# A two-way LSTM: TensorE products of 64 columns with 32 stationary columns instead of 128 with 16

### Which function is being tuned?

```python
def step(carry, xt):
    h, c = carry
    zg = xt @ Wi + h @ Wh + b
    i, f, g, o = jnp.split(zg, 4, axis=-1)
    c = jax.nn.sigmoid(f) * c + jax.nn.sigmoid(i) * jnp.tanh(g)
    h = jax.nn.sigmoid(o) * jnp.tanh(c)
    return ((h, c), h)
```

### Which lines change?

Each quarter of the weights is taken in four parts of 64 columns instead of two of 128. The stationary window has 32 columns instead of 16, so the four parts fill all 32 rows of a strip, and a block of state takes 56 columns of `l_state` instead of 24. A step and direction has 256 products of 64 columns instead of 128 of 128, the block transpose and the seeding of the bank cover 64 columns instead of 128, and the host's order of the weights and biases follows. The projections in DRAM have rows of 64 values instead of 128, and the loads of `l_xin` are twice as many at half the size.

```diff
-HALVES = 2
+HALVES = 4
 ROWS = 2 * EXPERTS
 QUARTER = GATES // 4
 COLS = QUARTER // HALVES
 AHEAD = 32
-STATE = 208
+STRIDE = ROWS * (2 * HALVES - 1)
+STATE = 9 * STRIDE
...
-                            at = (e * KT + k) * 24 + ROWS * (1 - half)
+                            at = (e * KT + k) * STRIDE + ROWS * (HALVES - 1 - half)
                             for j in range(4):
                                 first = j * QUARTER + half * COLS
                                 last = nc.tensor.matmul(c.psum[32 * j:32 * j + ROWS * HALVES, d, 0:COLS],
...
                 def columns(d, part):
-                    at = ROWS + EXPERTS * part
-                    return state[:, d, at:at + 196].rearrange("p (e x) -> p e x", x=49)[:, :, 0:48:24].rearrange("p e k -> p k e")
+                    at = ROWS * (HALVES - 1) + EXPERTS * part
+                    return state[:, d, at:at + EXPERTS * (2 * STRIDE + 1)].rearrange("p (e x) -> p e x", x=2 * STRIDE + 1)[
+                        :, :, 0:2 * STRIDE:STRIDE].rearrange("p e k -> p k e")
...
                 def rows(d, part):
-                    if HALVES == 1:
-                        return turned[:, d, :].rearrange("p (k g r) -> p g k r", k=KT, r=32)[:, :, :, EXPERTS * part:EXPERTS * (part + 1)]
-                    return turned[:, d, :].rearrange("p (g r) -> p g r", r=32)[:, :, 0:KT * ROWS].rearrange(
-                        "p g (k r) -> p g k r", r=ROWS)[:, :, :, EXPERTS * part:EXPERTS * (part + 1)]
+                    return turned[:, d, :].rearrange("p (g q r) -> p g q r", q=HALVES, r=ROWS)[:, :, :, EXPERTS * part:EXPERTS * (part + 1)]
...
-                            nc.vector.tensor_tensor(z[:, d, :].rearrange("p (g k e) -> p g k e", g=4, e=EXPERTS), rows(d, 0), rows(d, 1),
+                            nc.vector.tensor_tensor(z[:, d, :].rearrange("p (g q e) -> p g q e", q=HALVES, e=EXPERTS), rows(d, 0), rows(d, 1),
                                                     ALU.add).then_inc(sems["summed"][d], 1)
...
-            w = w.reshape(EXPERTS, KT, P, 4, KT, 4, 32).transpose(0, 1, 2, 5, 4, 3, 6)
-            o[l + "lstm_" + kind + way] = w.transpose(0, 2, 1, 3, 4, 5, 6).reshape(EXPERTS, P, KT, GATES)
+            w = w.reshape(EXPERTS, KT, P, 2, 2, KT, 4, 32).transpose(0, 2, 1, 6, 4, 5, 3, 7)
+            o[l + "lstm_" + kind + way] = w.reshape(EXPERTS, P, KT, GATES)
```

More of the change, by code:

```diff
@@ L1614, in lay_out @@
             w = v[l + "lstm_" + kind + way].reshape(EXPERTS, KT, P, 4, W)[:, :, :, order]
-            w = w.reshape(EXPERTS, KT, P, 4, KT, 4, 32).transpose(0, 1, 2, 5, 4, 3, 6)
-            o[l + "lstm_" + kind + way] = w.transpose(0, 2, 1, 3, 4, 5, 6).reshape(EXPERTS, P, KT, GATES)
+            w = w.reshape(EXPERTS, KT, P, 2, 2, KT, 4, 32).transpose(0, 2, 1, 6, 4, 5, 3, 7)
+            o[l + "lstm_" + kind + way] = w.reshape(EXPERTS, P, KT, GATES)
         b = v[l + "lstm_b_" + way].reshape(EXPERTS, 4, W)[:, order]
-        o[l + "lstm_b_" + way] = b.reshape(EXPERTS, 4, KT, 4, 32).transpose(0, 3, 2, 1, 4).reshape(EXPERTS, GATES)
+        o[l + "lstm_b_" + way] = b.reshape(EXPERTS, 2, 2, KT, 4, 32).transpose(0, 4, 2, 3, 1, 5).reshape(EXPERTS, GATES)
     return {n: np.ascontiguousarray(x) for n, x in o.items()}
```

### Where does the old version spend its time?

One profiled execution on the slowest core, in us unless ns is written; L12 is line 12 of the kernel. 1 busy time (PEld: TensorE's weight loads), 2 busy tenths in 40 slices (PEclk: granted clock), 3 DMA queues, 4 the chain that ended last, 5 costly groups with the idle time before them and its releaser, 6 DMA issues. The chain is left out here.

```text
span 15359.1 us, 1234531 instructions
## 1 busy us (share of the span) xinstructions
PE 13390.0 (87%) x551472; PEld 9604.6 (63%) x551472; DVE 10389.7 (68%) x42306; ACT 5778.6 (38%) x21940; POOL 943.3 (6%) x4275
## 2 busy tenths in 40 slices
PE   6999599797997978999999999999999999999965
PEld 5556322223223227888888888888888888888832
DVE  4885695793966946666666666666666666666612
ACT  3224284482762832333333333333333333333321
POOL 0000000000000000010010010100101001010000
PEclk8998799898998989999999999999999999999988
DMA  0000101102002020000000000000000000000011
GB/s 5 17 20 1 22 1 47 30 1 71 6 17 60 1 76 13 10 9 8 10 11 10 7 11 10 11 8 8 11 10 11 7 10 11 10 10 8 7 35 36
DMA packets 226460, 254.40 MB, mean 17 GB/s; under 512 B 35920, under 2 KB 202305, under 8 KB 217921
## 3 DMA queue, kind: packets, MB, share of 16 engines
q1 hardware_dynamic: 213280, 219.53, 5.0%
q10 hardware_dynamic: 6144, 12.60, 0.5%
q0 software_dynamic: 6688, 17.84, 0.4%
HBM read 138.16 MB, written 84.97 MB: 15 GB/s over the span
## 5 line engine op out<-in xcount | busy, mean ns | idle before, releaser
L1367 PE MATMUL banks<-l_wh,l_state 128*16 128x128 f16 x524288 | 8047.9, 219 | 824.5 <-DVE l_state L1439 637.9
L1367 PEld LDWEIGHTS banks<-l_wh,l_state 128*16 128x16 f16 x524288 | 7369.6, 90 | 1502.8 <-DVE l_state L1439 780.0
L1388 ACT ACTIVATE l_gates<-l_z 128x24 f32<-128x24 f32 x4096 | 912.1, 223 | 4913.6 <-DVE l_z L1424 4895.6
L985 DVE TENSOR_REDUCE r_best<-banks 128x2 f32<-128x1024 f32 x2048 | 2400.2, 1218 | 52.1 <-PE banks L978 28.0
L1197 ACT ACTIVATE t_probs<-banks 128x512 f32<-128x512 f32 x4096 | 2122.5, 605 | 379.0 <-PE banks L1148 373.2
L1427 DVE TENSOR_TENSOR l_kept<-l_gates,l_cell 128x8 f32<-128x8 f32 x4096 | 685.4, 167 | 1195.8 <-ACT l_gates L1388 1195.8
L1422 DVE STREAM_TRANSPOSE l_turned<-banks 128x128 f32<-128x128 f32 x4096 | 1296.3, 316 | 284.7 <-PE banks L1367 180.8
L1435 DVE TENSOR_TENSOR l_state<-l_opened,l_squashed 128x8 f16<-128x8 f32 x4096 | 805.0, 197 | 823.9 <-ACT l_squashed L1396 823.0
L1453 POOL COPY l_past<-l_h 128x8 f32 x4096 | 809.2, 198 | 7999.7 <-DVE l_state L1439 7999.3
L1148 PE MATMUL banks<-g_qs,g_ks 49*128 49x512 f16 x4096 | 1241.7, 390 | 55.7 <-ACT t_probs L1197 37.4
L1396 ACT ACTIVATE l_squashed<-l_cell 128x8 f32<-128x8 f32 x4096 | 855.7, 209 | 1087.4 <-DVE l_cell L1431 1087.4
(11 more groups left out here) (262 smaller groups left out, 7952.8 us busy)
## 6 DMA issues: line engine op xcount, KB each, us to landing
projections<-p_stage SPq DMA_DIRECT2D x128, 512.0 KB, 3.2
l_xin<-projections SPq DMA_DIRECT2D x1024, 64.0 KB
g_qs<-r_turned SPq DMA_DIRECT2D x1024, 0.2 KB
hidden_states<-l_past POOLq DMA_DIRECT2D x128, 128.0 KB, 3.3
b_past<-hidden_states SPq DMA_DIRECT2D x16, 1024.0 KB
m_weights<-in_L_ffn_w SPq DMA_DIRECT2D x192, 64.0 KB, 1.8
g_qs<-f_oT SPq DMA_DIRECT2D x96, 64.0 KB, 2.8
g_ks<-f_oT SPq DMA_DIRECT2D x96, 64.0 KB, 3.6
```

The costliest lines, as they stand in the source:

```text
L985: return c.nc.vector.tensor_reduce(self.best[:, unit % 2, 2 * m:2 * m + 2], c.psum[:, 4 + 2 * (m % 2):6 + 2 * (m % 2), :], AX, ALU.max)
L1367: last = nc.tensor.matmul(c.psum[32 * j:32 * j + ROWS * HALVES, d, 0:COLS], state[:, d, at:at + ROWS * HALVES], wh[:, part, d, e, k, first ...
L1388: nc.scalar.activation(gates[:, d, 0:3 * UNITS], z[:, d, 0:3 * UNITS], ACT.Sigmoid, scale=1 / PRODUCT).then_inc(sems["gated"][d], 1)
```

### How fast was the old version?

| | |
|---|---|
| time, median of 3 | 15357.05 us (15346.48 to 15367.13) |
| profiled execution | 15360.74 us, its span 15359.1 us |
| TensorE matmul busy | 13390.0 us (87%), 551472 instructions |
| weight load busy | 9604.6 us (63%) |
| VectorE busy | 10389.7 us (68%) |
| ScalarE busy | 5778.6 us (38%) |
| granted TensorE clock, 7000 to 14500 us | 1.00 of full speed |

### Did it help?

New time over old: 2.689, so slower.

The changed kernel takes 41291.89 us (41260.83 to 41325.76) against 15356.8 us, a ratio of 2.689 (2.684 to 2.694). The 2048 steps take it all: from the first product of the steps to the last they last from 5813.4 to 40543.7 us, 34,730 us, where they took 8,863 us (5778.6 to 14641.3). All else takes 6,529 us against 6,496.

What follows compares the result with a forecast made beforehand. The prediction took one direction's 4.18 us loop, with no engine full, to bound the steps; -67 - 27 + 48 + 20 = -26 ns a loop, times 2048 = -53 us, and stores nothing to +100 us, gave 15,290 us, range 15,080 to 15,950.

Steps and rivals of the forecast that it cites:

- the loop of one direction bounds the steps: LSTM steps: one direction's 4.18 us loop sets the pace, no engine is full, TensorE idles about 0.4 us in each 2.1.
- the transpose falls by 67 ns: VectorE's transpose in the loop: 64 fewer elements a partition at 1.04 ns each, from 316 ns down by about 67.
- the last product ends 27 ns earlier: End of a pass of products on TensorE: the last product finishes 27 ns earlier, -27 ns a loop.
- 1.5 ns on top for each round of four products: TensorE's pass: bound by columns streamed, plus 1.5 ns a round; 64 rounds instead of 32 add 48 ns a loop.
- the wider first weight load costs 20 ns: First weight load of a TensorE pass: its greater width adds some 20 ns a loop, a guess.
- the half as long pieces of the projections' stores: Outside the steps: 128 stores of projections, cut in pieces half as long, add nothing to 100 us.
- the strongest way to slower: TensorE's steps: if issue is limited to 6.8 ns per product or load, a pass takes 3.5 us, the kernel 20,890 us.
- the 16,100: Kernel time in us, about, if TensorE's issue limit is 4.2 ns for each product or weight load.
- the sum: Loop of one direction: -67 - 27 + 48 + 20 = -26 ns a loop, times 2048 = -53 us.

### Why was the prediction wrong?

The main cause, which the prediction did not contain, is the length of TensorE's loop body. The change doubles products and weight loads, so two steps in the body make 2048 instructions instead of 1024, and each of the 1024 iterations fetches them from memory again: ten packets of 16 KB, 33.7 us an iteration. With the body cut to one step and nothing else altered, the changed kernel took 16397.87 us instead of 41291.89, without these packets; with the body stretched to four steps, the kernel before took 24125.97 us (one run) instead of 15351.04, with ten packets in each of its 512 iterations, 34.2 us an iteration. The Trainium skill ("Runtime: NRT & Kernel Launch", section "Instruction fetch mechanics") says that TensorE's instruction memory holds 128 KiB or 2048 instructions and is refilled in blocks of 16 KiB, 256 instructions; the packets and the bursts of 128 products agree. By that figure a body of 2048 products and loads plus its waits is just past the size. The same section calls crossing a block mostly hidden; here it isn't, with some 3.5 us a block.

Step by step:

- That the loop of one direction bounds the steps, and TensorE has 0.4 us in 2.1 to spare: fits the kernel before. With its body cut to one step it took the same time (ratio 1.0005).
- That the transpose falls by 67 ns: right, 316 to 250 ns.
- That the last product ends 27 ns earlier: with the one-step body the mean product fell from 219 to 197 ns, so 22.
- That a pass (the products of one step and direction) stays bound by its columns, with 1.5 ns on top for each round of four products, +48 ns: wrong. This step took an overhead seen with 128 columns over to 64, where another limit binds. Products with their loads start 8.3 ns apart, 33.4 ns a round instead of the 28.2 that I assumed, and with half the load width or half the columns that number stayed (8.3 ns both times). A pass, from first start to last end, is 255 x 8.34 ns + 0.20 us = 2.33 us instead of 1.96.
- That the wider first weight load costs 20 ns: a guess, and harmless. The kernel before with 32 stationary columns took 1.0009 times its time (0.9999 to 1.0018).
- That the half as long pieces of the projections' stores cost up to 100 us: a store landed in 3.8 us instead of 3.2, and the kernel outside the steps took 6,529 us with the long body and 6,490 with the short one, against 6,496.
- That the strongest way to slower is a limit of issue, at 20,890 us for 6.8 ns an instruction and about 16,100 for 4.2: the right kind for the smaller part of the loss. The runs show 8.3 ns for a product with its load, 4.2 ns an instruction, and 16,398 us once the fetches are gone. That this is near the 16,100 is in part luck: counted as for 6.8 ns, 512 x 4.2 ns are 2.15 us a pass, no more than the passes took before, and nothing would be added; the 16,100 has no term written out for it. The limit makes at most 1,047 us of the 25,935.
- That the instructions might not stay with the engine was nowhere in the sum, a cost put at nothing without a reason; this step failed most. The page before had a hint: the queue of instructions moved 3.18 MB in all, so a loop of 1024 iterations was not being refetched, and nothing said how far from that edge it stood.

The 1,047 us come from three parts of the loop of one step, 4.79 us in the stretch read. The time from the first product to the transpose grew from 2.01 to 2.36 us. The shorter transpose gives back 0.07. The third part is the start of the products: in the kernel before it came 0.05 to 0.15 us after the state was ready, in the changed kernel with the one-step body 0.38 us after it (state 12003.28, product 12003.66), at each jump back. TensorE itself has no slack left there: 4.26 us of starts and 0.53 us of gap with the jump in it make the whole 4.79. In the kernel before, the jump shows nowhere; where passes run into each other there may be nothing issued ahead to hide it. That reading fits both traces, but no run isolated it, and none had the changed kernel's two steps in a body that stays with the engine.

The clock was a follower. Granted at 0.50 in the changed kernel, it came back to 1.00 with the short body. In the kernel before with the four-step body, blocks came 3.48 us apart at a granted clock of 0.54, where a block's products took some 3.3 us, and 3.4 to 3.9 us apart at 1.00, where they took 1.96.

### What carries over to other kernels?

Count the instructions in a hardware loop before unrolling it or splitting its products: two instructions for each product here, 64 bytes each, and look at the instruction queue of the profile. In this case 3 MB in all went with a body that stayed, and ten packets an iteration (171 MB) with a TensorE that ran at the pace of the fetch, some 3.5 us for 256 instructions. And between 128 and 64 columns a product with its own load stopped costing its columns (13.7 ns, then 8.3 ns, and still 8.3 at 32 columns), so splitting work into narrower products to shorten another engine's step gains nothing on TensorE below 8.3 ns a product in four column groups. Both were measured in this kernel alone.

### What did the runs show of the hardware?

- TensorE kept a body of 1024 products and loads (64 KB) between iterations and refetched all of one of 2048 (128 KB plus waits). The edge between the two was not measured.
- A fetched block of 16 KB came every 3.5 us or so, 4.7 GB/s, with the DMA queues otherwise nearly idle. The execution of the block before it overlapped: blocks of 128-column products that took some 3.3 us to execute (granted clock 0.54) came 3.48 us apart, those that took 1.96 us (1.00) 3.4 to 3.9 us apart.
- With four column groups in turn, a product with its weight load took 8.3 ns from start to start at the full clock, with 64 or 32 columns and with 32 or 16 stationary columns. At half the clock it was 13.1 ns with 64 columns, so this least time does not double with the clock. The Trainium skill ("TensorE: Matmul & The Clock Gate", section "Wait — 56ns, not 53.3ns?") states a floor of about 25 ns from one matmul's start to the next, however small. In each column group the products here are 33.4 ns apart, which is above that floor; across the four groups they are 8.3 ns apart, and there the measurement decides.
